# Variances of the second and third norm from ACT squares with a running sum, mean of the third norm from the first

### What does this kernel compute?

```python
def _layernorm(x, axis=-1, eps=1e-05):
    m = jnp.mean(x, axis=axis, keepdims=True)
    v = jnp.var(x, axis=axis, keepdims=True)
    return (x - m) / jnp.sqrt(v + eps)

# x: (16, 512, 128) float32
# attn: token shift, r/k/v = x_mixed @ W.T, running sums over time (decay, exp(k), v), (sigmoid(r) * wkv) @ Wo.T
# ffn: softmax gate, the best 2 of 8 experts (silu(x w1) * (x w3)) @ w2, plus 8 shared experts
x = x + _layernorm(attn(_layernorm(x)))      # first norm inside, second norm outside
x = x + _layernorm(ffn(_layernorm(x)))       # third norm inside, fourth norm outside
```

### What does the change do?

The second norm's variance is the sum of squares of the projection in PSUM, scaled by 1/128, taken by ACT with `accum_out`. The third norm takes the mean of the first (the second norm adds rows of mean zero to x, so the mean of x does not change), and its variance is a sum of squares of x minus that mean, by ACT as well. ACT also adds epsilon. The statistics and aggregates of both norms leave DVE, whose remaining pieces are put in a new order; POOL's nbias of the third norm reads the first norm's negative mean. DVE gets one more small operation per group in the first statistics (`nmean1s`). Left out below: the new semaphores `squares2` and `squares3`, two that go, and the constant column `epsc` of epsilon.

```diff
@@ -202,9 +202,9 @@
         mv1 = sb("mv1", [P, NB * J, 2])
         veps1, nmean1 = sb("veps1", [P, NB * J]), sb("nmean1", [P, NB * J])
         rstd1, nbias1 = sb("rstd1", [P, NB * J]), sb("nbias1", [P, NB * J])
-        st3 = sb("st3", [P, J, 6])
-        mv3 = sb("mv3", [P, 2, J, 2])
-        veps3, nmean3 = sb("veps3", [P, 2, J]), sb("nmean3", [P, 2, J])
+        nmean1s = sb("nmean1s", [P, NB * J])
+        var2, var3 = sb("var2", [P, J]), sb("var3", [P, J])
+        veps3, epsc = sb("veps3", [P, J]), sb("epsc", [P, 1])
         rstd3, nbias3 = sb("rstd3", [P, 2, J]), sb("nbias3", [P, 2, J])
         st2 = sb("st2", [P, J, 6])
         mv2 = sb("mv2", [P, J, 2])
...
@@ -533,8 +534,14 @@
                 if within(d, NB):
                     scatter(1, par)
                 if within(r, NB):
-                    rsqrt(Own(pool, own["pool3"], 1, r, pool_passed), ln3_stats, r + 1,
-                          veps3[:, par, :], nmean3[:, par, :], rstd3[:, par, :], nbias3[:, par, :], ln3_rstd, J)
+                    tiles = slice(r * J, (r + 1) * J) if isinstance(r, int) else bass.ds(r * J, J)
+                    me = Own(pool, own["pool3"], 1, r, pool_passed)
+                    pool.wait_ge(ln3_stats, r + 1)
+                    pool.sem_inc(pool_passed, 1)
+                    me.did(g.tensor_tensor(rstd3[:, par, :], veps3[:, :], mhalf[:, 0:J], ALU.pow))
+                    me.settle()
+                    g.tensor_tensor(nbias3[:, par, :], nmean1[:, tiles], rstd3[:, par, :], ALU.mult).then_inc(ln3_rstd, 1)
+                    me.end()
                 if within(b, NB):
                     pool.wait_ge(ln2_stats, b + 1)
                     pool.sem_inc(pool_passed, 1)
...
@@ -656,12 +663,33 @@
                     wait(act, v_psum, a - 1)
                     act.wait_ge(xT_psum, a + 1)
                     s.activation(xT[:, q, 2:T + 2], ps_xT[:, :], ACT.Copy).then_inc(xT_ready, 1)
+                if within(r, NB):
+
+                    act.wait_ge(residual_done, r + 1)
+                    act.sem_inc(act_passed, 1)
+                    for j in range(J):
+                        last = s.activation(an[:, j, :], xcols(r)[:, j, :], ACT.Square, bias=tiles_of(nmean1s, r)[:, j:j + 1],
+                                            scale=D ** -0.5, accum_out=var3[:, j:j + 1])
+                    last.then_inc(squares3, 1)
+                    act.wait_ge(squares3, r + 1)
+                    s.activation(veps3[:, :], var3[:, :], ACT.Identity, bias=epsc[:, 0:1]).then_inc(ln3_stats, 1)
                 for n in splits(t):
                     if n % (E // 2) == 0:
                         act.wait_ge(w13_in[n // (E // 2)], 32 if n == 2 * E else 16)
                         act.sem_inc(act_passed, 1)
                     hi, _, raw_w = weight(n)
                     s.activation(hi, raw_w, ACT.Copy).then_inc(hi_ready, 1)
+                if within(b, NB):
+
+                    act.wait_ge(attn_psum, b + 1)
+                    wait(act, residual_done, b)
+                    act.sem_inc(act_passed, 1)
+                    for j in range(J):
+                        last = s.activation(an[:, j, :], ps_attn[:, j * D:(j + 1) * D], ACT.Square, scale=D ** -0.5,
+                                            accum_out=var2[:, j:j + 1])
+                    last.then_inc(squares2, 1)
+                    act.wait_ge(squares2, b + 1)
+                    s.activation(veps2[:, :], var2[:, :], ACT.Identity, bias=epsc[:, 0:1]).then_inc(ln2_stats, 1)
                 if within(r, NB):
 
                     wait_turns(act, scattered, SEL * J * 16, r, par)
...
@@ -671,8 +699,8 @@
                         .then_inc(xf_ready, 1)
                 if within(b, NB):
 
-                    wait(act, residual_done, b)
                     act.wait_ge(ln2_rstd, b + 1)
+                    act.sem_inc(act_passed, 1)
                     for j in range(J):
                         last = s.activation(an[:, j, :], ps_attn[:, j * D:(j + 1) * D], ACT.Copy, scale=rstd2[:, j:j + 1])
                     last.then_inc(an_ready, 1)
...
@@ -929,6 +957,7 @@
                 stats1.settle()
                 tiles = slice(start * J, stop * J)
                 v.tensor_scalar(veps1[:, tiles], mv1[:, tiles, 1], EPS, None, ALU.add)
+                v.tensor_scalar(nmean1s[:, tiles], mv1[:, tiles, 0], -(D ** -0.5), None, ALU.mult)
                 v.tensor_scalar(nmean1[:, tiles], mv1[:, tiles, 0], -1.0, None, ALU.mult).then_inc(ln1_stats, 1)
 
             first_stats(0)
...
@@ -972,11 +1001,9 @@
                 m, b, r, c = t - 2, t - 3, t - 4, t - 5
                 bp, rp, cp = 1 - par, par, 1 - par
                 has_m, has_b, has_r, has_c = (within(n, NB) for n in (m, b, r, c))
-                ln3 = Own(dve, own["ln3"], J + 1, r)
                 mix = Own(dve, own["mix"], 7, b)
                 mix.n = 2
                 mix_next = Own(dve, own["mix"], 7, m)
-                ln2 = Own(dve, own["ln2"], J + 1, b)
                 rsd = Own(dve, residual_done, 1, r)
                 route = Own(dve, own["route"], 10, c)
                 place = Own(dve, own["place"], 10, c)
...
@@ -1021,26 +1048,6 @@
                     wait(dve, attn_psum, b - 1)
                     v.scalar_tensor_tensor(out=y[:, bp, :], in0=th[:, bp, :], scalar=1.0, in1=vb[:, :],
                                            op0=ALU.add, op1=ALU.mult).then_inc(y_ready, 1)
-
-                def l_stats(j):
-                    if j == 0:
-                        dve.wait_ge(attn_psum, b + 1)
-                        dve.sem_inc(dve_passed, 1)
-                    ln2.did(v.bn_stats(st2[:, j, :], ps_attn[:, j * P:(j + 1) * P]))
-
-                def l_aggr():
-                    ln2.settle()
-                    dve.sem_inc(dve_passed, 1)
-                    for j in range(J):
-                        last = v.bn_aggr(mv2[:, j, :], st2[:, j, :])
-                    ln2.did(last)
-
-                def l_done():
-                    ln2.settle()
-                    ln2.end()
-                    wait(dve, an_ready, b)
-                    v.tensor_scalar(veps2[:, :], mv2[:, :, 1], EPS, None, ALU.add).then_inc(ln2_stats, 1)
-
 
                 def r_max():
                     dve.wait_ge(logits_psum, c + 1)
...
@@ -1141,26 +1148,7 @@
                 def residual():
                     dve.wait_ge(an_ready, r + 1)
                     rsd.did(v.tensor_tensor(xcols(r), an[:, :, :], xcols(r), ALU.add))
-
-                def third_stats(j):
-                    if j == 0:
-                        rsd.settle()
-                        rsd.end()
-                        dve.sem_inc(dve_passed, 1)
-                    ln3.did(v.bn_stats(st3[:, j, :], xcols(r)[:, j, :]))
-
-                def third_aggr():
-                    ln3.settle()
-                    dve.sem_inc(dve_passed, 1)
-                    wait(dve, xf_ready, r - 1)
-                    dve.sem_inc(dve_passed, 1)
-                    for j in range(J):
-                        last = v.bn_aggr(mv3[:, rp, j, :], st3[:, j, :])
-                    ln3.did(last)
-                    ln3.settle()
-                    ln3.end()
-                    v.tensor_scalar(veps3[:, rp, :], mv3[:, rp, :, 1], EPS, None, ALU.add)
-                    v.tensor_scalar(nmean3[:, rp, :], mv3[:, rp, :, 0], -1.0, None, ALU.mult).then_inc(ln3_stats, 1)
+                    rsd.end()
 
                 def run(has, *parts):
                     if has:
...
@@ -1174,14 +1162,11 @@
 
 
                 for has, *parts in (
-                        (has_b, m_vb, m_aprev, m_ekcnt), (has_r, residual), (has_b, m_cnt), (has_r, (third_stats, 0)),
-                        (has_b, m_wkv), (has_r, (third_stats, 1)), (has_b, m_y), (has_r, (third_stats, 2), (third_stats, 3)),
-                        (has_r, third_aggr),
-                        (has_b, (l_stats, 0)), (has_c, r_max), (has_b, (l_stats, 1)), (has_c, r_diff),
-                        (has_b, (l_stats, 2)), (has_c, r_cand), (has_b, (l_stats, 3)), (has_c, r_best), (has_m, m_bprev),
-                        (has_c, r_one), (has_b, l_aggr), (has_c, r_rest), (has_m, m_ekv), (has_c, r_rmax),
-                        (has_b, l_done), (has_c, r_cand2, r_cand3, r_best2, r_two, r_both, p_gates, p_sums, p_rank,
-                                          p_gates2, p_pick, p_rows)):
+                        (has_b, m_vb), (has_r, residual), (has_b, m_aprev, m_ekcnt, m_cnt), (has_c, r_max),
+                        (has_b, m_wkv), (has_c, r_diff), (has_b, m_y), (has_c, r_cand, r_best), (has_m, m_bprev),
+                        (has_c, r_one, r_rest), (has_m, m_ekv),
+                        (has_c, r_rmax, r_cand2, r_cand3, r_best2, r_two, r_both, p_gates, p_sums, p_rank,
+                         p_gates2, p_pick, p_rows)):
                     run(has, *parts)
                 for g in first_groups(t):
                     first_stats(g)
```

More of the change, by code:

```diff
@@ L33 @@
 LOWEST = -3.0e38
-CONSTS = 22
+CONSTS = 23
```

(5 more changed lines are left out.)

### What does the profiler show before the change?

How to read it: one execution, slowest core, us unless ns; L and a number is a source line. 1 busy time by engine, 2 the same in 40 slices (tenths; PEclk the granted TensorE clock), 3 DMA queues, 4 the chain that set the end, 5 groups by cost and what they waited for, 6 DMA issues and landing times.

```text
span 838.6 us, 16415 instructions
## 1 busy us (share of the span) xinstructions
PE 686.6 (82%) x4587; PEld 584.5 (70%) x4587; DVE 495.4 (59%) x1738; ACT 339.4 (40%) x739; POOL 435.5 (52%) x460
## 2 busy tenths in 40 slices
PE   4555757778663459999999989999899999999992
PEld 2233324334342339999889889999899987888882
DVE  6898977978978453433334334433333338778774
ACT  3454535544452313434333334334334424454452
POOL 4224775887888754666565546666556621111111
PEclk9898887977996579999999999999999999999997
DMA  9223791111111256212888673112722122343331
GB/s 281 82 67 108 267 330 52 56 44 66 45 61 54 95 172 233 54 54 65 285 291 287 228 248 112 54 54 57 267 73 57 48 78 88 111 132 100 113 104 46
DMA packets 82231, 105.16 MB, mean 125 GB/s; under 512 B 16247, under 2 KB 66187, under 8 KB 78746
## 3 DMA queue, kind: packets, MB, share of 16 engines
q1 hardware_dynamic: 63040, 51.42, 20.2%
q0 software_dynamic: 19136, 53.41, 18.6%
q10 hardware_dynamic: 26, 0.01, 0.0%
HBM read 126.64 MB, written 38.83 MB: 197 GB/s over the span
## 4 chain that ended last, share of the span: by engine, by line
PE 56%; DVE 13%; POOL 10%; DMA 9%; issue 9%; ACT 2%; SPq 0%; DVEq 0%; POOLq 0%; ACTq 0%
PE bank L864 13%; PE bank L762 10%; PE bank L764 10%; PE bank L763 10%; POOL xs_rows L529 7%; PE bank L779 6%; DMA w13h<-expert_weights,wcol 5%; DMA xs_rows<-xf,idx 2%; PE bank L787 2%; PE bank L881 2%; PE bank L813 2%; PE bank L788 1%; DVE w13l L1191 1%; DMA w13l<-expert_weights,wcol 1%; POOL rstd L511 1%
## 5 line engine op out<-in xcount | busy, mean ns | idle before, releaser
L580 POOL DMA_INDIRECT ys_rows<-raw,yrow x142 | 141.0, 993 | 136.2 <-ACT raw L708 109.6
L529 POOL DMA_INDIRECT xs_rows<-xf,idx x128 | 140.9, 1101 | 47.5 <-issue 35.1
L511 POOL TENSOR_TENSOR rstd<-veps,mhalf 128x4 f32<-128x4 f32 (+2 forms) x37 | 45.4, 1226 | 156.4 <-DVE nmean L1340 122.3
L695 ACT ACTIVATE xT<-bank 128x512 f32<-128x512 f32 x142 | 85.1, 600 | 94.0 <-PE bank L764 90.6
L1245 DVE TENSOR_TENSOR th<-bank,xT 128x512 f32<-128x512 f32 x72 | 49.8, 692 | 92.2 <-PE bank L764 92.1
L1245 DVE TENSOR_TENSOR ekcnt<-bank,xT 128x512 f32<-128x512 f32 x70 | 48.4, 692 | 90.4 <-PE bank L764 90.3
L762 PE MATMUL bank<-xsTh,w13h 128*128 128x256 f32 x288 | 85.9, 298 | 9.8 <-DMA w13h<-expert_weights,wcol 8.7
L762 PE MATMUL bank<-xsTh,w13l 128*128 128x256 f32 x280 | 82.7, 295 | 2.3 <-DMA w13l<-expert_weights,wcol 2.3
L764 PE MATMUL bank<-xsTh,w13h 128*128 128x256 f32 x288 | 82.0, 285 | 0.0
L763 PE MATMUL bank<-xsTl,w13h 128*128 128x256 f32 x288 | 82.0, 285 | 0.0
L764 PE MATMUL bank<-xsTh,w13l 128*128 128x256 f32 x280 | 79.6, 284 | 0.0
(11 more groups left out here) (170 smaller groups left out, 1631.7 us busy)
## 6 DMA issues: line engine op xcount, KB each, us to landing
xs<-xs_rows SPq DMA_DIRECT2D x71, 130.0 KB, 2.2
stage<-ys_rows SPq DMA_DIRECT2D x16, 512.0 KB, 4.2
x_all<-in_L_attn_x_dram SPq DMA_DIRECT2D x16, 256.0 KB, 5.2
stage<-in_L_ffn_w_e_dram SPq DMA_DIRECT2D x4, 1024.0 KB, 6.2
xfT_batches<-xfT SPq DMA_DIRECT2D x16, 256.0 KB, 2.1
expert_weights<-w13h SPq DMA_DIRECT2D x1, 4096.0 KB, 14.5
expert_weights<-w13l SPq DMA_DIRECT2D x1, 4096.0 KB, 30.0
xfT<-xfT_batches SPq DMA_DIRECT2D x16, 256.0 KB, 2.7
```

The costliest lines, as they stand in the source:

```text
L511: me.did(g.tensor_tensor(rs, ve, mhalf[:, 0:width], ALU.pow))
L529: pool.indirect_dma_start(xs_d[:, :], bass.IndirectOffsetOnAxis(ap=idx[:, q, k * J + j:k * J + j + 1], axis=0), xf[:, q, j, :], None).then ...
L580: pool.indirect_dma_start(ys_d[:, :], bass.IndirectOffsetOnAxis(ap=yrow[:, at, j:j + 1], axis=0), ys[:, at % 2, j * D:(j + 1) * D], None, ...
L695: s.activation(sg[n], ps_g[n][:, :], ACT.Silu).then_inc(silu_ready, 1)
```

### How long did it take before?

| | |
|---|---|
| median of 3 runs | 835.09 us (833.62 to 836.92) |
| profiled execution | 840.38 us, span 838.6 us |
| PE busy | 686.6 us (82%) |
| PEld busy | 584.5 us (70%) |
| DVE busy | 495.4 us (59%), 1738 instructions |
| ACT busy | 339.4 us (40%), 739 instructions |
| POOL busy | 435.5 us (52%), 460 instructions |
| chain that ended last | PE 56%, DVE 13%, POOL 10%, DMA 9%, issue 9%, ACT 2% |

### Did it help?

Run time went up by 3.9%.

The kernel after took 868.80 us (median of 4 runs, 867.37 to 871.26) against 834.76 us before (833.62 to 836.92). The ratio is 1.0389, 95% interval 1.0363 to 1.0414: slower by 34 us.

A forecast was written before the change was run, and what follows sets the result against it. The prediction took a new once-per-batch ring of 16.6 us, against POOL's 14.8 us, to bound the mixing stage. Over about 14 steps that costs 25 us, less 5 us; 835 plus 20 gives 855 us, range 828 to 876 us.

The forecast's parts named there:

- the loop that closes once per batch: Mixing stage: a new ring from xf through xT, third norm's squares, rstd and nbias to xf, 16.6 us against 14.8 us.
- POOL sets the step before, so taking work off DVE brings nothing: Mixing stage: POOL's work fills nearly all of each 14.8 us step, so lighter DVE can give back only a little.
- the 4.5 us a step: Mixing stage, DVE: eight statistics of 0.29 us and their aggregates leave it, about 4.5 us a step.
- The third norm's squares stand behind the xT copy, and POOL's rstd waits for them: Mixing stage, ACT: squares come behind the xT copy though their input is ready long before; squares and addition add 2.2 us.
- The sum for a steady step, 12.4 and 2.2 and 1.7 and 0.3 us, 16.6 us: Mixing stage: xf to xT, third squares and addition, rstd and nbias until xf, second squares' push; 16.6 against 14.8 us.
- the old part of the loop: Mixing stage: from the start of xf to the end of xT, taken as 12.4 us from the kernel before.
- may lengthen it: Mixing stage: DVE's y now stands behind the logits, which may lengthen the 12.4 us ring; no size given.
- Minus 5 us for the first steps and for less contention: Mixing stage: 5 us taken off the 25 us loss, for first steps where DVE is fullest and for less contention.
- The other side, 821 us: Mixing stage: ring waits shrink, POOL stays the limit, lighter DVE saves 1 us on 14 steps; faster by over 0.5%: 0.16.

### Why was the prediction right in its direction and its loop, and where it was off?

The prediction was 855 us, 20 us slower, within 828 to 876 us; 868.8 us was measured, 34 us slower (ratio 1.0389, 1.0363 to 1.0414). The main cause is the one that it named, the place of the third norm's squares, together with a second one to which it gave no price, VectorE's new order. The change lengthens the loop that closes once per batch through ACT, PE, DVE and POOL until it is longer than POOL's own work in a step. The number that shows it: with the third norm's squares moved on ScalarE to where it waited for PE, and nothing else touched, the kernel took 839.7 us instead of 868.8 us. With VectorE's order put back and the squares left where they are, it took 851.6 us.

**POOL sets the step before, so taking work off DVE brings nothing.** Right. DVE lost 34 us of busy time and no time was gained. With the second norm alone moved to ScalarE the kernel took 836.9 us, the same as before within the interval (ratio 0.9995 to 1.0044). The relief itself was put too high: of the 4.5 us a step that the prediction took off DVE, 2.1 us are found (34 us over 16 batches).

**The third norm's squares stand behind the xT copy, and POOL's rstd waits for them.** Right. POOL waited 2.9 us in each step for ScalarE's addition, where it had not waited before. With the third norm alone moved, the kernel took 849.3 us, 14 us of the 34.

**The sum for a steady step, 12.4 and 2.2 and 1.7 and 0.3 us, 16.6 us.** Measured 17.1 us over the six steps from the 7th to the 13th batch. That the two lie so near is in part luck. The pieces of one turn of 17.6 us were 13.8 us from xf to the end of the xT copy, 1.9 us of squares and addition, and 1.9 us until the next xf. So the squares were priced slightly too high, and the old part of the loop was taken over as if it stayed at 12.4 us, which was the longest of six turns before (11.7 us in the mean). It grew to 13.4 us in the mean: VectorE's new order makes the scan wait for the second norm's output, and y wait for the logits. The prediction said of y only that it "may lengthen it" and gave it no price. Put back, y's place alone gave 10 us (858.6 us) and the residual's place behind the scan another 7 us (851.6 us). The first of these was gained in the first steps, the step after the 7th batch being still 16.5 us; the second is what brought the steady step down. In that last kernel all squares stand where the sum has them, and its steady step was 14.9 us and not 16.6 us, as the old part of the loop had shrunk to 10.3 us. So in the steady steps it takes both the squares' place and VectorE's order to lift the loop over POOL's 14.8 us. With the squares in place, half of the whole loss goes with VectorE's order; the new order without the squares was not tried.

**Minus 5 us for the first steps and for less contention.** This is the step that failed, and it had the wrong sign. The kernel after was already 8 us behind at the first batch and 20 us at the 7th. From the first batch to the 14th it lost 25 us, as much as the sum had given for all its steps; the 8 us at the start and the 5 us taken off make up the rest of the miss. The 8 us come from the same squares: at the first batch ScalarE waited 7.24 us for PE at the xT copy with the squares behind it, and with the squares moved ahead of that wait the first rstd started at 47.4 us instead of 57.1 us, and that of the 7th batch at 155.5 us instead of 173.1 us (before: 49.3 and 153.2 us). Before, DVE was the fullest engine there (54.4 of the 60 us from 40 to 100 us), which is why a gain was credited. After, it was busy for 40.0 us of the same stretch, but it waited for the norm's output, ScalarE waited 4.0 and 4.6 us for PE at the next two xT copies, and the first two turns of ScalarE, from xf to xf, took 39.7 us together (60.23 to 99.93 us) against 34.0 us before (55.57 to 89.58 us). TensorE's granted clock in that stretch was also lower, 0.74 against 0.89 of full speed, and its projections took 861 ns against 735 ns; with the squares moved it was 0.86. Clock and loss went together, and how much of the first steps' loss is the clock was not tried. Moving the weight splits out of the loop did not help (869.2 us), as DVE then waited for them.

**The contributions do not add.** The second norm alone costs nothing and the third alone 14 us, and both with VectorE's old order 17 us. With the new order they cost 34 us; with the new order and the third norm's squares moved, 5 us. In the steady steps this fits a loop with slack against another limit: only what exceeds POOL's 14.8 us is paid, and each part draws on the same slack, some 3 us, by the 11.7 us of the loop before. The first steps, in which most of the loss lies, were not taken apart in this way.

**The other side, 821 us.** It needed POOL to stay the limit. With the third norm's squares moved it was the limit again, and the step became 14.5 us against 14.8 us, 0.3 us and not the 1 us that the price of 821 us assumed.

### What carries over to other kernels?

When work moves from a full engine to an idle one, find the loop that closes once per step and add the work to it at the place in program order where it will stand. A share of 40% busy says nothing of that place; with VectorE's new order in place, 2 us of squares behind a copy cost 29 us that the same squares in an existing wait did not. Look at the filling of the pipeline by itself, too: a piece that stands behind a long wait there starts only after it; here the first batch came 8 us late. Give reordered pieces a price of their own: each piece that waits for another engine moves that wait in front of all that stands behind it. And a loop pays only for what exceeds the next limit, so one half of a change can look free and the whole be dear.

### What did the runs show of the hardware?

The reading of the accumulator, in which ACT hands over the sum that it has run up, is a row of its own and costs ACT nothing here. ACT's timeline after:

```profile
222.23 0.39 ACT L671 ACTIVATE an<-x_all,nmean1s 128x128 f32 x1
222.52 0.19 ACT L671 ACTIVATION_READ_ACCUMULATOR an<-x_all,nmean1s 128x1 f32 x1
222.62 0.39 ACT L671 ACTIVATE an<-x_all,nmean1s 128x128 f32 x1
...
224.10 0.26 ACT L688 ACTIVATE an<-bank 128x128 f32<-128x128 f32 x1
224.26 0.19 ACT L688 ACTIVATION_READ_ACCUMULATOR an<-bank 128x1 f32 x1
224.35 0.27 ACT L688 ACTIVATE an<-bank 128x128 f32<-128x128 f32 x1
```

Squares of 128 elements from SBUF follow each other at 0.39 us with the reading between them, and four take 1.64 us (222.23 to 223.87), as long as four norm pieces without it (1.65 us). From PSUM they follow at 0.25 us. The Trainium skill, page "ScalarE: Activation LUTs", section "Rules for kernel authors", budgets about 0.3 us for an ACTIVATE whose bias is a pointer operand of one value for each partition, plus about 0.83 ns for each element, which would be an estimate of 0.41 us by that page; the rows from SBUF, which have such a bias, agree with 0.39 us. The squares from PSUM are given none, so this budget is not meant for them; their rows are shorter, 0.26 to 0.28 us.

POOL's nbias stretches when a DVE operation with two inputs in SBUF runs beside it. Two rows of the timeline of before:

```profile
184.01 1.21 DVE L1003 TENSOR_TENSOR_SCAN Aprev<-decay,ekv 128x510 f32<-128x510 f32 x1
184.10 1.12 POOL L513 TENSOR_TENSOR nbias<-nmean,rstd 128x4 f32<-128x4 f32 x1 [0.18 <-POOL rstd L511]
```

The nbias ends with the scan, at 185.22 us, and takes 1.12 us; in the kernel after it takes 0.19 us at 208.19 us, where DVE waits, and 0.28 us at 225.69 us, where it ends as a shorter DVE operation of that kind does (0.69 us from 225.23 us). The Trainium skill, page "SBUF — State Buffer", section "SBUF: two separate sides", says that a DVE operation with two inputs in SBUF and a GpSimd operation that reads SBUF lock each other out for a whole instruction; these rows agree. That relief was on POOL, and it brought nothing while POOL waited for ACT.
